# Layer 2: products over the edges without a step instead of sums over all edges

### Which function is being tuned?

```python
def _L2_gnn_ref(x, adj, W, b, att_src, att_dst):
    xp = (x @ W.T + b).reshape(Bx, Lx, Hh, Cc)
    a_src = jnp.einsum('blhc,hc->bhl', xp, att_src[0])
    a_dst = jnp.einsum('blhc,hc->bhl', xp, att_dst[0])
    scores = jax.nn.leaky_relu(a_src[:, :, None, :] + a_dst[:, :, :, None], negative_slope=0.2)
    eye = jnp.eye(Lx, dtype=bool)
    mask = jnp.where((adj > 0) | eye, 0.0, -jnp.inf)
    alpha = jax.nn.softmax(scores + mask[:, None, :, :], axis=-1)
    out = jnp.einsum('bhij,bjhc->bihc', alpha, xp)
    return out.reshape(Bx, Lx, Hh * Cc)
```

### What was edited?

Layer 2 no longer multiplies all edges with V. GpSimd subtracts the cut step matrix from the mask, as int32 words, into a buffer of its own (`NOSTEP`), once per head; TensorE then multiplies the edges with a step with the three parts of U, and the edges without a step with the three parts of V, each as one matmul of 3 x 33 = 99 columns. `mask_products` and `mask_sums` are gone for layer 2. There are four passes per head through two PSUM banks in place of two, each taken with a reduction over the three parts. `combine` has two operations per head in place of three, `OWN` of layer 2 is 2 in place of 3 (one tile per head moves from VectorE to ScalarE), and the order of the calls in `together`, `opening` and `closing` is another one on every engine.

```diff
-OWN = {2: 3, 3: 3}
+OWN = {2: 2, 3: 3}
...
-        self.merged = layer == 3
-        self.OW = 2 * self.W * (NP if self.merged else 1)
+        self.parted = layer == 2
+        self.passes = 4 if self.parted else 2
+        self.OW = (1 if self.parted else 2) * self.W * NP
...
+        NOSTEP = sb("nostep", [128, T, N], F8)
+        nostep_bits = NOSTEP[:, :, :].rearrange("p t n -> p (t n)").bitcast(I32)
...
+            def no_steps(L, b, h):
+                s = s23[L.layer]
+                pool.wait_ge(s.g_ready, 3 * (L.H * b + h) + 3)
+                at_least(pool, s.o_ready, L.passes * (L.H * b + h))
+                pool.sem_inc(wait_taken, 1)
+                pool.tensor_tensor(nostep_bits, mask_bits, G_bits[:, h % 2, :], ALU.subtract).then_inc(s.nostep_done, 1)
...
+                if L.parted:
+                    pool.tensor_tensor(own, tth[:, :, W:2 * W], R[:, :, h:h + 1].to_broadcast([128, T, W]), ALU.mult)\
+                        .then_inc(s.combined, 1)
+                    pool.wait_ge(s.combined, n + 1)
+                    pool.tensor_tensor(own, own, tth[:, :, 0:W], ALU.add).then_inc(s.combined, 1)
...
             def take(L, b, h, q):
...
-                if L.merged:
-                    dve.tensor_reduce(whole, OP[q][:, 0:4 * L.OW].rearrange("p (i n k) -> p i k n", i=4, n=NP),
-                                      AX.X, ALU.add).then_inc(s.o_evac, 1)
-                else:
-                    dve.tensor_copy(whole, OP[q][:, 0:4 * L.OW].rearrange("p (i k) -> p i k", i=4)).then_inc(s.o_evac, 1)
+                hf = q % 2
+                kinds = slice(q // 2 * W, (q // 2 + 1) * W) if L.parted else slice(0, 2 * W)
+                dve.wait_ge(s.o_ready, L.passes * (L.H * b + h) + q + 1)
+                dve.tensor_reduce(tt[:, 4 * hf:4 * hf + 4, h, kinds],
+                                  OP[hf][:, 0:4 * L.OW].rearrange("p (i n k) -> p i k n", i=4, n=NP),
+                                  AX.X, ALU.add).then_inc(s.o_evac, 1)
...
             def products(L, b, h, q):
...
+                if L.parted and q == 2:
+                    pe.wait_ge(s.nostep_done, L.H * b + h + 1)
+                if h >= 1 or q >= 2:
+                    pe.wait_ge(s.o_evac, m - 1 + (CREDIT if L.layer == 3 else 0))
...
                     for j in range(T):
-                        if L.merged:
-                            mm = pe.matmul(room, G[:, h % 2, j, 128 * i:128 * i + 128],
-                                           pc[:, j, h, :, :].rearrange("p n k -> p (n k)"),
-                                           start=(j == 0), stop=(j == T - 1))
+                        if L.parted:
+                            edges = G[:, h % 2, j, 128 * i:128 * i + 128] if q < 2 else NOSTEP[:, j, 128 * i:128 * i + 128]
+                            first = L.OW * (2 * (L.H * j + h) + q // 2)
                         else:
-                            for n in range(NP):
-                                mm = pe.matmul(room, G[:, h % 2, j, 128 * i:128 * i + 128], pc[:, j, h, n, :],
-                                               start=(j == 0 and n == 0), stop=(j == T - 1 and n == NP - 1))
+                            edges = G[:, h % 2, j, 128 * i:128 * i + 128]
+                            first = L.OW * (L.H * j + h)
+                        mm = pe.matmul(room, edges, PCf[:, first:first + L.OW], start=(j == 0), stop=(j == T - 1))
```

More of the change, by code:

```diff
@@ L264, in build @@
         TTf = RSf
+        w2_nat, w3_cat, w3_nat, b2_rep = (RSf[:, k * 128:(k + 1) * 128] for k in range(4))
         O = UVf[:, 0:N].rearrange("p (t c) -> p t c", t=T)
@@ L737, in opening @@
                 root(0, second[0], 0)
+                normal(0, second[0], 0)
+                root(0, second[0], 1)
+                no_steps(L2, first[0], 0)
+                no_steps(L2, first[0], 1)
+                root(0, second[0], 2)
+                root(0, second[0], 3)
                 combine(L2, first[0], 0)
-                normal(0, second[0], 0)
+                normal(0, second[0], 1)
+                no_steps(L2, first[0], 2)
                 combine(L2, first[0], 1)
+                normal(0, second[0], 2)
@@ L741, in opening @@
+                normal(0, second[0], 3)
+                root(0, second[0], 4)
+                no_steps(L2, first[0], 3)
                 combine(L2, first[0], 2)
-                root(0, second[0], 1)
-                normal(0, second[0], 1)
+                normal(0, second[0], 4)
+                root(0, second[0], 5)
+                root(0, second[0], 6)
+                normal(0, second[0], 5)
+                normal(0, second[0], 6)
+                root(0, second[0], 7)
+                normal(0, second[0], 7)
@@ L767, in closing @@
+                root(1, second[0], 1)
+                normal(1, second[0], 0)
+                root(1, second[0], 2)
+                normal(1, second[0], 1)
+                normal(1, second[0], 2)
+                root(1, second[0], 3)
+                normal(1, second[0], 3)
+                combine(L3, first[0], 0)
+                root(1, second[0], 4)
+                combine(L3, first[0], 1)
+                normal(1, second[0], 4)
+            def closing(last_but_one, last):
                 combine(L3, last_but_one[0], 2)
-                root(1, last[0], 3)
@@ L954, in steps @@
                     if h >= 2:
-                        act.wait_ge(s.o_ready, 2 * (L.H * b + h - 2) + 2)
+                        act.wait_ge(s.o_ready, L.passes * (L.H * b + h - 2) + 2)
+                    if h >= 2 and L.parted:
+                        act.wait_ge(s.nostep_done, L.H * b + h - 1)
                     act.wait_ge(q_loaded[n % NQ], q_count(b, g, general, n))
@@ L1083, in together @@
+                expo(0, *ahead, 6)
+                square(*ahead, 4)
+                square(*ahead, 5)
+                pt_copy(0, ahead[0], 5)
+                square(*ahead, 6)
+                pt_copy(0, ahead[0], 6)
+                expo(0, *ahead, 7)
+                square(*ahead, 7)
+                xt(1, ahead[0], 0)
+                pt_copy(0, ahead[0], 7)
+                edges(ahead[0], 0)
+                xt(1, ahead[0], 1)
+                lift(1, *ahead, 0)
                 xtb(L3, middle[0], 0)
@@ new lines, in together @@
+                cast(L3, middle[0], 1, 1)
+                expo(1, *ahead, 2)
+                steps(L3, *middle, 0, 0)
+                edges(ahead[0], 1)
+                lift(1, *ahead, 3)
+                cast(L3, middle[0], 1, 0)
+                pt_copy(1, ahead[0], 1)
+                steps(L3, *middle, 0, 1)
+                steps(L3, *middle, 1, 0)
+                lift(1, *ahead, 4)
+                pt_copy(1, ahead[0], 2)
+                edges(ahead[0], 2)
+                steps(L3, *middle, 1, 1)
@@ new lines, in together @@
+                steps(L3, *middle, 2, 0)
+                expo(1, *ahead, 3)
+                steps(L3, *middle, 2, 1)
+                steps(L3, *middle, 3, 0)
+                lift(1, *ahead, 5)
+                steps(L3, *middle, 3, 1)
+                expo(1, *ahead, 4)
+                edges(ahead[0], 3)
+                pt_copy(1, ahead[0], 3)
+                steps(L3, *middle, 4, 0)
+                expo(1, *ahead, 5)
+                steps(L3, *middle, 4, 1)
+                lift(1, *ahead, 6)
@@ L1104, in opening @@
                 pt_copy(0, first[0], 1)
-                square(*first, 2)
                 expo(0, *first, 2)
@@ L1108, in opening @@
                 lift(0, *first, 3)
-                square(*first, 4)
                 pt_copy(0, first[0], 2)
@@ L1122, in opening @@
                 lift(0, *first, 7)
-                square(*first, 6)
                 pt_copy(0, first[0], 6)
@@ new lines, in opening @@
+                expo(1, *second, 1)
+                lift(1, *second, 2)
+                cast(L3, first[0], 0, 0)
+                cast(L3, first[0], 1, 1)
+                steps(L3, *first, 0, 0)
+                lift(1, *second, 3)
+                cast(L3, first[0], 1, 0)
+                steps(L3, *first, 0, 1)
+                pt_copy(1, second[0], 1)
+                edges(second[0], 1)
+                expo(1, *second, 2)
+                expo(1, *second, 3)
+                steps(L3, *first, 1, 0)
@@ new lines, in opening @@
+                lift(1, *second, 4)
+                steps(L3, *first, 1, 1)
+                steps(L3, *first, 2, 0)
+                steps(L3, *first, 2, 1)
+                edges(second[0], 2)
+                pt_copy(1, second[0], 2)
+                steps(L3, *first, 3, 0)
+                lift(1, *second, 5)
+                steps(L3, *first, 3, 1)
+                expo(1, *second, 4)
+                pt_copy(1, second[0], 3)
+                edges(second[0], 3)
+                steps(L3, *first, 4, 0)
@@ L1259, in closing @@
+                expo(1, *second, 5)
+                steps(L3, *first, 4, 1)
+                lift(1, *second, 6)
+                pt_copy(1, second[0], 4)
```

(112 more changed lines are left out.)

1312 lines of the change are left out of this document (595 added, 717 removed).

### What did one profiled run look like?

The page is one execution under the profiler, slowest core; times in us unless marked ns, Lnnn a source line. Parts: engine busy times, 40 slices in busy tenths (PEclk is TensorE's granted clock), DMA queues, the critical chain, the costliest instruction groups (busy, mean ns, idle before and its releaser), DMA issues. The chain is left out here.

```text
span 1511.2 us, 46310 instructions
## 1 busy us (share of the span) xinstructions
PE 1386.5 (92%) x18300; PEld 1163.5 (77%) x18300; DVE 1263.0 (84%) x2677; ACT 1127.7 (75%) x1410; POOL 583.2 (39%) x758
## 2 busy tenths in 40 slices
PE   7899999999999989999899998999899998987673
PEld 4566978788787978879787887879688796877673
DVE  3447889998899889998799987999789988897697
ACT  5467769885897859985698857978599867975292
POOL 1221342525253541544325252445425535261314
PEclk9899999999999999999999999999999999997886
DMA  3203033120613125040431206122160403201050
GB/s 127 74 1 120 27 91 93 56 87 6 168 30 101 42 59 144 2 140 7 105 94 57 86 6 156 43 73 70 39 164 1 141 7 85 43 29 57 5 127 16
DMA packets 53804, 105.01 MB, mean 69 GB/s; under 512 B 15569, under 2 KB 32082, under 8 KB 52562
## 3 DMA queue, kind: packets, MB, share of 16 engines
q1 hardware_dynamic: 53586, 101.93, 24.4%
HBM read 37.95 MB, written 4.19 MB: 28 GB/s over the span
## 5 line engine op out<-in xcount | busy, mean ns | idle before, releaser
L959 ACT ACTIVATE arena<-Q,kbig 128x1024 fp8e4<-128x1024 f32 x480 | 513.6, 1138 | 50.1 <-PE op L2618 45.9
L2502 PE MATMUL sp<-xT,aT 128*128 128x512 f32 x512 | 253.6, 619 | 22.7 <-DVE nmax L1471 14.1
L1682 DVE TENSOR_TENSOR arena<-arena,mask 128x768 int32<-128x768 int32 (+1 forms) x288 | 258.3, 910 | 4.9 <-ACT arena L959 4.4
L646 POOL TENSOR_TENSOR MVf<-MVf,RSf 128x136 f32<-128x136 f32 (+1 forms) x80 | 71.2, 890 | 406.2 <-DVE MVf L1644 367.8
L1471 DVE CUSTOM_DVE_ANT_0 arena<-sp,arena 128x1024 f32<-128x1024 f32 x128 | 156.1, 1220 | 85.6 <-ACT arena L879 83.0
L2592 PE MATMUL pj<-PCf,mask 128*128 128x136 bf16 (+1 forms) x3072 | 205.9, 228 | 12.2 <-issue 11.2
L603 POOL TENSOR_SCALAR vare<-mv 128x1 f32<-128x1 f32 x128 | 63.3, 494 | 395.2 <-DVE mv L1499 395.1
L2592 PEld LDWEIGHTS pj<-PCf,mask 128*128 128x128 fp8e4 x3072 | 199.5, 98 | 18.6 <-issue 15.9
L2613 PE MATMUL op<-PCf,arena 128*128 128x102 bf16 x4096 | 202.6, 210 | 9.6 <-DVE arena L1682 9.4
L1666 DVE TENSOR_SCALAR arena<-Q,kneg 128x1024 fp8e4<-128x1024 f32 x288 | 208.0, 779 | 2.0 <-PE op L2618 0.9
L2613 PEld LDWEIGHTS op<-PCf,arena 128*128 128x128 fp8e4 x4096 | 195.9, 98 | 13.1 <-issue 10.7
(11 more groups left out here) (134 smaller groups left out, 2014.8 us busy)
## 6 DMA issues: line engine op xcount, KB each, us to landing
Q<-QR SPq DMA_DIRECT2D x96, 512.0 KB, 6.4
adj_in<-in_adj_dram SPq DMA_DIRECT2D x64, 512.0 KB, 5.8
mask<-maskN SPq DMA_DIRECT2D x8, 1024.0 KB, 5.3
XA<-in_x_dram SPq DMA_DIRECT2D x8, 512.0 KB, 5.6
out_dram<-y_out SPq DMA_DIRECT2D x7, 512.0 KB, 8.2
mask<-maskN SPq DMA_DIRECT2D x8, 128.0 KB, 3.7
out_dram<-y_out SPq DMA_DIRECT2D x2, 256.0 KB, 2.3
att<-in_L_gnn_a_dram SPq DMA_DIRECT2D x16, 0.1 KB, 1.6
```

The costliest lines, as they stand in the source:

```text
L959: act.activation(G[:, h % 2, j, :], Q[n % NQ][:, :], ACT.Relu, scale=STEEP, bias=kbig[:, j, h:h + 1], saturate=False).then_inc(s.relu_done, 1)
L1682: dve.tensor_tensor(G_bits[:, h % 2, words], G_bits[:, h % 2, words], mask_bits[:, words], ALU.bitwise_and).then_inc(s.g_ready, 1)
L2502: pe.matmul(SP[:, n * HALF:(n + 1) * HALF], aT[:, 128 * i:128 * i + 128], xT[:, n * HALF:(n + 1) * HALF], start=True, stop=False)
```

### What were the times without the change?

| | |
|---|---|
| time, median of 3 runs | 1513.85 us (1511.73 to 1514.59) |
| profiled execution: its time, its span | 1512.97 us, 1511.2 us |
| TensorE matmul (PE) busy | 1386.5 us, 92% |
| VectorE (DVE) busy | 1263.0 us, 84% |
| ScalarE (ACT) busy | 1127.7 us, 75% |
| GpSimd (POOL) busy | 583.2 us, 39% |
| ScalarE step tiles, 128x1024, x480 | 513.6 us |
| VectorE `mask_sums` of layer 2, 128x396 x16 and 128x264 x8 | 9.1 us and 3.4 us |
| GpSimd combine op L650 of layer 3, 128x136 x56 | 36.3 us, 649 ns each |

### What was expected?

The prediction took TensorE to bound the kernel: 12.0 us per graph off it, less 3 to 4 us given back, leaves about 8.3 us per graph, 66 us in all: 1447 us, range 1423 to 1485.

### Faster or slower?

Change in run time: +3.0%.

The changed kernel took 1557.96 us (median of 4 runs, 1556.81 to 1559.17) against 1513.73 us: a ratio of 1.0298, 95% interval 1.0272 to 1.0324. It is 44 us slower. The profiled execution spans 1557.2 us.

The account below looks back on a forecast made before the run.

Parts of the forecast that it names:

- The subtraction: GpSimd's new operation per head in layer 2: about 3.3 us each, 13 us per graph, covered by a head's first two passes.
- TensorE's work: Layer 2's matmuls: 295.2 us of products replaced by 4096 of 99 columns at about 199 us, 12.0 us less per graph.
- The kernel is bound by TensorE: In the loop, about one graph: matmuls busy for 172.6 of 180 us, VectorE 157.9, ScalarE 141.7, GpSimd 75.2.
- The give back: 3 to 4 of TensorE's 12 us per graph lost to VectorE's equal load and layer 2's 16 handovers instead of 8.
- VectorE about breaks even: VectorE's added reductions offset by dropped copies, step tiles, evacuations and one small operation; it stays near 158 us a graph.
- The cover: Each head's first two passes in layer 2 hide GpSimd's subtraction of about 3.3 us.
- The way to the other side: Subtraction two or three times as long, slowing VectorE; third passes wait some 4 us: about 1545 us; slower had 0.10.

### Why was the prediction wrong?

The forecast was 1447 us, in a range of 1423 to 1485; the kernel took 1558 us, 3.0% slower than before. Of the 111 us between forecast and result, 51 are the subtraction and 60 are a gain that did not come.

**The main cause.** The subtraction on GpSimd, which the forecast took for free, costs 51 us: with it cut from 2048 words to 64 per head the changed kernel took 1507.1 us instead of 1558.0. It did so mostly by holding up VectorE: one step tile beside a subtraction took up to 4.8 us for 0.74 us, and VectorE was busy for 67 us longer. And the 96 us that TensorE was to be spared had little to give: even without the subtraction the kernel is only 0.6% faster than before (ratio 0.9944, 0.9926 to 0.9962).

**TensorE's work: right.** It was said that 4096 matmuls of 99 columns at about 48.5 ns take 199 us in place of 295 us. Without the long subtraction they took 200.7 us. In the changed kernel they took 213.9 us (102.4 and 111.5): of the products with `nostep` one in seven ran at the lower of the two clocks, at 285 ns where the others took 208 ns.

**"The kernel is bound by TensorE": the first step that failed.** It was read from 172.6 busy us in 180, and each microsecond taken from TensorE was counted as one of the period, less a third for friction. With 98 us of TensorE's matmuls taken out of the kernel before and nothing else changed, it fell from 1511 to 1489.7 us: a fifth of the work came back as time. With 71 us off VectorE as well, which was busy for 158 of 180 us, it fell by 27 us more, to 1463.1 us. The busy share of 96% told how full TensorE was, and not what its work was worth. The give back, meant for friction between two equally loaded engines, was put at 3 to 4 of 12 us per graph; it was all 12, as a graph took 177.4 us before and 178.2 us in the changed order with the small subtraction. What that kernel gained lies behind the loop: its last graph comes to the exponentials of layer 2 at 1370.2 us, against 1367.7 us before, and its span ends at 1505.9 us against 1511.2 us.

**"VectorE about breaks even": right by its own work, wrong in the kernel.** VectorE's own work was to change by next to nothing. With the small subtraction VectorE is busy for 1269.4 us, against 1263.0 us before. With the full one it is 1336.7 us. Of the 67 us between them 55 are in the step tiles, held while a subtraction was under way, and most of the rest in the cuts and in one copy of the last graph.

**The subtraction: the step that failed by its missing term.** It was put at 3.3 us by scaling two small operations, with room on GpSimd and the first two passes of a head to cover it, and so at no cost in time. It took 4.69 us, and 4.5 us at the least. The cover held nearly: TensorE waited 3.4 us in the whole kernel for the subtraction itself. What the sum left out is what it does to VectorE: TensorE waited 32.4 us ahead of the third and fourth passes for evacuations of VectorE, against 0.8 us with the small subtraction. The Trainium skill, GPSIMD Engine Reference, section "3.1 Elementwise — side-by-side cycle accounting", has 4497 ns for a `tensor_tensor` addition of 2048 float32 elements; the shortest subtraction in the trace, of 2048 int32 words, took 4497 ns as well. Its length in GpSimd's queue is the smaller part of its price: with small powers in its place that held the queue for 3.5 us per head the kernel took 1516.0 us, 9 us over the run with 64 words. The other 42 us go with the data that it moves and with its greater length. Cutting it into eight pieces freed VectorE (its step tiles fell from 244.3 to 201.9 us), but the pieces took 6.6 us per head, 5.7 us of it even at their shortest, and TensorE waited 45.5 us for them: 1568.1 us.

**The way to the other side: right in kind, and near by luck.** It was said that the subtraction beside VectorE would take two or three times as long and slow VectorE, so that each third pass waits some 4 us and the kernel takes 1545 us; slower had a chance of 0.10. VectorE was slowed, and the time was 1558 us. But the subtraction was 1.4 times the forecast length, the third passes waited 1.1 us per head on the average (36.7 us in 32 heads), and the 12 us per graph that this sum still counted as saved did not come. Two misses cancelled for the most part. It was not asked which of VectorE's operations would run beside the subtraction: in each turn of the loop three of the four subtractions hold one of its step tiles.

**What stays open.** In the changed order with the small subtraction, 71 us off VectorE gave nothing, 103 us off ScalarE 2 to 3 us and 101 us off TensorE 17 us. So no one of these engines' work holds the period by itself. That the waits between the engines hold it is argued from this, and which chain of them does was not found. Nor was it measured how much of the difference between 1489.7 us (TensorE relieved in the old order) and 1507.1 us belongs to the new order, how much to the doubled handovers and how much to the 32 step tiles moved to ScalarE. One price of the new order can be read, though its share of the time can't: even with the small subtraction GpSimd was busy for 174.8 us with the normalized rows of layers 0 and 1, where the kernel before had 130.3 us, as more of them fell beside VectorE's cuts, and TensorE waited 15.2 us for such rows for 2.7 us before. The new order was needed, at least as the subtractions were placed here: with the calls in the old one the changed kernel took 1693.4 us, where subtractions waited 120.3 us for the cuts ahead of them and 106.1 us for the products that still read their buffer.

### What carries over to other kernels?

A high busy share names the engine that is full, not the price of its work: before building on it, take the same amount of its work out of the kernel you have and see what comes back; here it was 21 us for 98 us. An engine with much idle time is not by that a free place for a long elementwise operation. GpSimd was busy for 39% of the time, and 150 us of subtractions on it cost 51 us, mostly because VectorE's step tiles were held beside them. So ask which operations of VectorE will run beside the new one, and count the stall on the path through VectorE to TensorE. Cutting the operation into pieces shortened the holds here, but it made the operation longer, and TensorE waited for that instead.

### What was not expected of the hardware?

The lower clock is a second price of new waits. In the changed kernel each graph has a place where TensorE waits for GpSimd's normalized rows and then for VectorE's scaling: 15.2 and 17.5 us in all, for 2.7 and 2.2 us in the kernel before. The windows there, in the columns of the windows view above:

```profile
562.00:568.00 6.00, 1.78 (x28) 1.38 (x24) 5.33 (x19) 1.71 (x2) 3.27 (x5) 0.89 0.13 37
568.00:572.00 4.00, 3.78 (x5) 1.47 (x7) 3.07 (x15) 0.00 (x0) 1.42 (x2) 0.50 0.26 77
572.00:576.00 4.00, 3.71 (x23) 3.27 (x23) 2.55 (x6) 2.79 (x4) 0.00 (x0) 0.82 0.02 4
```

and TensorE's timeline in them:

```profile
565.42 0.33 PE L2547 MATMUL sp<-identf,XB 128*128 128x128 f32 x1 [2.01 <-POOL XB L622]
567.97 3.75 PE L2572 MATMUL sp<-xT,aT 128*128 128x512 f32 x4 [2.22 <-DVE aT L1506]
...
576.30 1.88 PE L2572 MATMUL sp<-xT,aT 128*128 128x512 f32 x4
```

TensorE was busy for 1.8 us of the six before; then the granted clock is 0.50, which is 1.2 GHz, and four score matmuls take 3.75 us where the next four take 1.88 us. Over the kernel the score matmuls of this form rose from 253.6 to 270.4 us and the mean clock fell from 0.970 to 0.944; with 101 us of TensorE's work taken out in the changed order with the small subtraction it fell from 0.951 to 0.938, and the score matmuls took 279.5 us for 270.5, so a part of that relief went into slower matmuls. How much of the time the clock costs by itself was not isolated.

The conflict of VectorE and GpSimd is mutual. The subtractions that began while VectorE was in an operation with two inputs from SBUF, one in each turn of the loop, took 5.23 us and not 4.5. With the subtraction cut into eight, 256 words took 712 ns at the least and up to 1576 ns.
